# Finding each row's first edge: the count over leaf keys on ScalarE by summed signs, beside VectorE's count inside the gathered leaves

### What is the reference?

```python
x = x + _L0_gnn_ref(_layernorm(x), src, dst, ...)      # attention: softmax over each row's edges
x = x + _L0_ffn_ref(_layernorm(x)[None], ...)[0]       # top-2 of 8 experts
x = x + _L1_gnn_ref(_layernorm(x), batch0, edge_index, 64, ...)
x = x + _L1_ffn_ref(_layernorm(x)[None], ...)[0]       # top-1 of 8 experts

# inside the attention, `row` is src:
s = einsum('ehd,ehd->eh', q[row], k[col])
m = segment_max(s, row);  p = exp(s - m[row])
out = segment_sum(p / segment_sum(p, row)[row] * v[col], row)
```

### Which lines change?

The count over leaf keys moves from VectorE to ScalarE. ScalarE reads the leaf keys where TensorE left them (`pf`, in PSUM), so the copy to `leaves` goes. It takes the sign of (key + 0.5 - row), which is never zero, and sums the 512 signs with the same instruction's accumulator; the sum is 512 minus twice the number of keys below, so the leaf is `-0.5 * sum + 512/2 - 1`, at least 0. VectorE makes the bias of each row (`row_edge`), turns ten sums at a time into leaf numbers (`pick_leaves`, three small instructions in place of two), and does the passes inside the gathered leaves. It picks the first ten leaves ahead of its first pass, the second ten right behind them and still ahead of that pass, and a further ten at each tenth pass. GpSimd's and TensorE's streams are as before.

```diff
     PER = SL // LEAF
     BATCH = 10
+    assert PER * P == LEAF
...
-        leaves = sb("leaves", [P, PER * P])
         below = sb("below", [P, 2, LEAF], BF16)
+        side = sb("side", [P, 2, LEAF], BF16)
+        row_edge = sb("row_edge", [P, NB])
...
+            @block.scalar
+            def _(act):
+                act.wait_ge(leaves_ready, 1)
+                act.wait_ge(edge_ready, 1)
+                for b in range(NB):
+                    if b >= 2:
+                        act.wait_ge(counted, b - 1)
+                    nc.scalar.activation(side[:, b % 2, :], pf[:], ACT.Sign, bias=row_edge[:, b:b + 1],
+                                         accum_out=ahead[:, b:b + 1]).then_inc(counted, 1)
+
             @block.vector
             def _(dve):
                 link = chained(dve, chain)
                 link(nc.vector.tensor_copy(first[:], rows[:].rearrange("p (j l) -> p j l", l=LEAF)[:, :, 0]))
                 nc.vector.tensor_tensor(spread[:], ident[:].unsqueeze(1).to_broadcast([P, PER, P]),
                                         first[:].unsqueeze(2).to_broadcast([P, PER, P]), ALU.mult).then_inc(spread_ready, 1)
-                dve.wait_ge(leaves_ready, 1)
-                link(nc.vector.tensor_copy(leaves[:], pf[:]))
                 dve.wait_ge(made, 1)
+                nc.vector.tensor_scalar(row_edge[:], row_no[:], -1.0, 0.5, ALU.mult, ALU.add).then_inc(edge_ready, 1)
+
+                def pick_leaves(n):
+                    at = slice(n * BATCH, (n + 1) * BATCH)
+                    dve.wait_ge(counted, (n + 1) * BATCH)
+                    link(nc.vector.tensor_scalar(leaf[:, at], ahead[:, at], -0.5, LEAF / 2 - 1.0, ALU.mult, ALU.add))
+                    link(nc.vector.tensor_scalar(leaf[:, at], leaf[:, at], 0.0, None, ALU.max))
+                    nc.vector.tensor_copy(leaf_int[:, at], leaf[:, at]).then_inc(leaf_ready, 1)
+
+                pick_leaves(0)
                 for b in range(NB):
-                    if b >= 2:
-                        dve.wait_ge(counted, b - 1)
-                    nc.vector.tensor_scalar(below[:, b % 2, :], leaves[:], row_no[:, b:b + 1], None, ALU.is_lt,
-                                            ALU.add, accum_out=ahead[:, b:b + 1]).then_inc(counted, 1)
-                    if b % BATCH == BATCH - 1:
-                        dve.wait_ge(counted, b + 1)
-                        at = slice(b + 1 - BATCH, b + 1)
-                        link(nc.vector.tensor_scalar(leaf[:, at], ahead[:, at], -1.0, 0.0, ALU.add, ALU.max))
-                        nc.vector.tensor_copy(leaf_int[:, at], leaf[:, at]).then_inc(leaf_ready, 1)
-                for b in range(NB):
+                    if b % BATCH == 0 and b // BATCH + 1 < NB // BATCH:
+                        pick_leaves(b // BATCH + 1)
                     dve.wait_ge(gathered[b % RING], b // RING * 16 + 16)
                     if b >= 2:
                         dve.wait_ge(searched, b - 1)
```

More of the change, by code:

```diff
@@ L515, in row_starts @@
         leaves_ready = st.sem("rs_leaves_ready")
+        edge_ready = st.sem("rs_edge_ready")
         counted = st.sem("rs_counted")
```

### What did one profiled run look like?

The page is one execution under the profiler, slowest core; times in us unless marked ns, Lnnn a source line. Parts: engine busy times, 40 slices in busy tenths (PEclk is TensorE's granted clock), DMA queues, the critical chain, the costliest instruction groups (busy, mean ns, idle before and its releaser), DMA issues. The chain is left out here.

```text
span 5721.6 us, 65773 instructions
## 1 busy us (share of the span) xinstructions
PE 3772.0 (66%) x15212; PEld 2665.9 (47%) x15213; DVE 3878.9 (68%) x5855; ACT 2014.0 (35%) x7614; POOL 2607.6 (46%) x2633
## 2 busy tenths in 40 slices
PE   5455075566666666666666664478986655797998
PEld 2232065344444444444444442365554655334887
DVE  6888787688888888888888765672222799703111
ACT  1111000455555555555555442333332010222332
POOL 0000358777777777777777655403442300001332
PEclk9777555688888888888888766679998577897999
DMA  3001211888888888888888997431112300400111
GB/s 103 34 34 54 92 31 52 251 242 241 241 242 240 242 241 240 242 241 241 242 240 241 200 179 175 139 128 46 55 53 74 122 0 0 143 14 23 49 53 32
DMA packets 362247, 788.16 MB, mean 138 GB/s; under 512 B 61955, under 2 KB 207536, under 8 KB 361517
## 3 DMA queue, kind: packets, MB, share of 16 engines
q0 software_dynamic: 187264, 597.05, 38.4%
q1 hardware_dynamic: 174900, 190.14, 9.7%
HBM read 641.84 MB, written 146.06 MB: 138 GB/s over the span
## 5 line engine op out<-in xcount | busy, mean ns | idle before, releaser
L1034 POOL DMA_INDIRECT at_kv<-kv_table,at_index x1920 | 1814.5, 945 | 667.1 <-issue 553.1
L1067 PE MATMUL at_sums<-at_weighted,ident 128*128 128x264 f32 x3840 | 1344.3, 510 | 872.0 <-DVE at_weighted L1175 872.0
L1067 PEld LDWEIGHTS at_sums<-at_weighted,ident 128*128 128x128 f32 x3840 | 900.9, 246 | 1285.6 <-DVE at_weighted L1175 1072.1
L1119 ACT ACTIVATE at_state<-at_state,at_fade 128x33 f32<-128x33 f32 x3840 | 870.6, 310 | 142.0 <-DVE at_state L1185 142.0
L1156 DVE TENSOR_TENSOR at_product<-at_kv,at_query 128x1024 f32<-128x1024 f32 x480 | 586.2, 1221 | 299.5 <-DMA at_kv<-kv_table,at_index 295.7
L1163 DVE TENSOR_REDUCE at_score<-at_product 128x32 f32<-128x1056 f32 x480 | 601.4, 1253 | 49.4
L1175 DVE TENSOR_TENSOR at_weighted<-at_kv,at_power 128x1056 f32<-128x1056 f32 x480 | 598.8, 1248 | 0.0
L1058 PE MATMUL at_query<-q_all,ident 128*128 x960 | 354.8, 458 | 88.4 <-PEq L887 76.6
L1110 ACT ACTIVATE at_power<-at_gap 128x32 f32<-128x32 f32 x480 | 96.5, 201 | 864.9 <-DVE at_gap L1169 864.9
L1058 PEld LDWEIGHTS at_query<-q_all,ident 128*128 128x128 f32 x960 | 236.3, 246 | 149.6 <-issue 89.3
L1727 POOL IOTA routed_slots_node<- 128x50 f32 x1 | 0.2, 173 | 666.3 <-ACTq L1724 666.3
(11 more groups left out here) (574 smaller groups left out, 6324.8 us busy)
## 6 DMA issues: line engine op xcount, KB each, us to landing
part_states<-at_state SPq DMA_DIRECT2D x480, 136.0 KB, 3.5
at_kv<-kv_table,at_index POOLq DMA_INDIRECT x1920, 4.0
kv_table<-qkv_kv SPq DMA_DIRECT2D x50, 260.0 KB, 2.1
xn<-mixture_y SPq DMA_DIRECT2D x12, 896.0 KB, 8.5
mixture_w<-in_L_ffn_W SPq DMA_DIRECT2D x16, 512.0 KB, 8.7
routed_wd<-in_L_ffn_Wd SPq DMA_DIRECT2D x8, 1024.0 KB, 11.9
extra_states<-at_empty SPq DMA_DIRECT2D x1, 6800.0 KB, 35.6
jr_more<-extra_states SPq DMA_DIRECT2D x7, 952.0 KB, 6.9
```

Source lines behind the costliest of these rows:

```text
L1034: nc.gpsimd.indirect_dma_start(kv[:, u, j, :], None, kv_dram, bass.IndirectOffsetOnAxis(ap=index[:, u, j:j + 1], axis=0)).then_inc(gathere ...
L1067: last = nc.tensor.matmul(to, ident[:], weighted[:, u % RING, j, :], start=(j == 0), stop=(j == QUAD - 1))
L1119: last = nc.scalar.activation(state[:, u % SLOTS, at], state[:, (u - 1) % SLOTS, at], ACT.Copy, scale=fade[:, u % RING, h:h + 1])
```

### What were the times without the change?

| what | value |
|---|---|
| time, median of 3 | 5721.67 us (5721.58 to 5724.18) |
| the profiled execution's own time | 5723.76 us |
| its span | 5721.6 us |
| busy in the span: TensorE / VectorE / ScalarE / GpSimd | 66% / 68% / 35% / 46% |
| `row_starts` in the span, first to last VectorE instruction | 571.8 to 675.8 us |
| VectorE / ScalarE / GpSimd busy, 571.7 to 676 us | 74.3 / 0.0 / 47.6 us |

### What happened to the run time?

Change in run time: -0.38%.

| what | before | after |
|---|---|---|
| time, median of 7 (lowest to highest) | 5721.67 us (5716.91 to 5724.18) | 5699.44 us (5691.52 to 5710.28) |
| ratio after / before | | 0.9962, 95% interval 0.9951 to 0.9973 |
| span of the profiled execution | 5721.6 us | 5689.8 us |
| stage `row_starts`, first VectorE instruction to end of last pass | 571.78 to 675.44: 103.66 us | 572.78 to 654.66: 81.88 us |

The change made the program 22.2 us faster by the medians (15.4 to 28.0 us by the interval). In the traces the stage itself became 103.66 - 81.88 = 21.78 us shorter.

A forecast was written before the change was run, and what follows sets the result against it. GpSimd's gather issue bounds the stage: fifth gather at 590.5 us, 45 more at 1.285 us to 648.3, plus 5.15 gives 653.5 against 675.4, saving 21.9 us. Predicted program time 5700 us, range 5695 to 5707.

The forecast's parts named there:

- The stage is paced by GpSimd's gathers: Stage `row_starts`: after the fifth gather, 45 more follow at 1.285 us each, GpSimd's own pace (0.94 gather, about 0.3 issue).
- ScalarE's pass with the accumulator: Leaf counts on ScalarE: 0.70 us a pass, from 0.583 us for 128x512 in PSUM, with the accumulator on top.
- The wait for twenty counts: VectorE picks the second ten leaves before its first pass, so the fifth gather goes at 590.5 us instead of 588.0.
- The table load for the sign: Before ScalarE's counts: the load should pass while ScalarE waits for the leaf keys; no size given.
- The way in which it could have been slower: ScalarE passes over 2.1 us outlast the old stage; at 2.3 us, about 5736 us; chance of slower 0.02.

### Why was the prediction right?

The main cause: before the change GpSimd issued four gathers and then stood still for 24.46 us, until VectorE had made all 50 leaf counts and could begin to free the four buffers. After the change that wait is 2.85 us, and nothing else in the stage moved by as much as 1 us. The stage went from 103.66 to 81.88 us, 21.78 us less, and the program became 22.2 us faster (ratio 0.9962, 0.9951 to 0.9973).

- **The stage is paced by GpSimd's gathers, once they may run.** The prediction took 1.285 us for each from the trace before, and 45 of them behind the fifth. After the change they took 1.294 us each. It called this pace GpSimd's own. That step is 3% off: the two parts that it named, 0.94 us and about 0.3 us, make 1.24 us and not 1.285, and with eight buffers in place of four the pace was 1.250 us. So the ring of four adds 0.044 us to each gather, which the profile books as issue. It didn't matter for the forecast, which took the pace from the trace before, with the same ring.
- **The gain is the overlap, not the second engine.** With ScalarE counting but VectorE waiting for all 50 counts, the stage took 101.73 us, 1.9 us less than before, and the program's time stayed (ratio 0.9994, 0.9985 to 1.0004). With the new order and no ScalarE at all, the stage took 85.21 us, so reordering alone brought 18.5 of the 21.8 us, and the program was faster by a ratio of 0.9974 (0.9963 to 0.9986). ScalarE's part on top of the order is 3.3 us. Of these, 2.6 us are in the 45 intervals from the fifth gather to the last, where VectorE alone needed 1.33 us for a block as long as it had leaf counts to make (60.86 us in place of 58.23), 0.9 us come ahead of the fifth gather, and behind the last gather VectorE alone was 0.2 us shorter.
- **ScalarE's pass with the accumulator.** The prediction took 0.70 us, from a row of 0.583 us for a pass without one. Fifty passes start 0.662 us apart. By the Trainium skill ("ScalarE: Activation LUTs", section "What ACT_TABLE_LOAD costs") a pass over 512 elements with a bias from memory takes about 280 + 0.833 x 512 = 706 ns, an estimate from its figures; the first such pass here took 0.69 us in the trace, so the trace agrees. The page's overlap of about 93 ns between passes would give 0.61 us from start to start; the measured distance is 0.662 us, here with an accumulator read between two passes, and that decides. The row that the prediction started from, 0.583 us, stood for a pass without an accumulator; the 0.12 us that it added were an estimate, 0.04 us too much.
- **The wait for twenty counts.** The prediction put the fifth gather at 590.5 us, 2.5 us later than GpSimd could issue it. It went at 591.36 us in a stage that began 1.00 us later, so at 590.36. That it agrees within 0.2 us is luck, as two errors cancel: the first pass inside a leaf began at 589.86 us, 0.7 us earlier than predicted when the stage's later start is taken off (twenty passes at 0.662 us take 0.76 us less than at 0.70), and from that pass's end to the gather were 0.75 us where the prediction had 0.1. The term itself is shown: when the second ten leaves were picked behind the first four passes, the gap of 2.85 us ahead of the fifth gather fell to 0.30 us, and the stage to 79.76 us.
- **The table load for the sign** was to pass unseen while ScalarE waited. It didn't happen at all: the trace after has the same table loads as the one before, none of them in this stage.
- **The way in which it could have been slower**, passes on ScalarE of over 2.1 us each, was a factor of three away from the 0.662 us measured.
- **How close the total came.** The stage's saving was forecast as 21.9 us and measured as 21.78. The program was forecast at 5700 us, and its median is 5699.44 us. The second agreement is in part luck, since seven executions of the changed kernel ranged from 5691.52 to 5710.28 us. The stage in the traces is the stronger evidence.

### What carries over to other kernels?

Where two rounds run one behind the other on one engine, and the second one frees the buffers of a third engine's transfers, look at how long that third engine stands still; the gain of interleaving is that wait, not the work moved. Try the new order on the same engine first: here it brought 85% of the stage's gain without a second engine, because two of VectorE's passes (1.33 us) take hardly longer than one gather (1.29 us). Then look for what the first transfers still wait for: picking a batch later or doubling the ring took another 2.1 and 4.6 us off the stage.

### What did the runs show of the hardware that was not expected?

**A stage far behind the change moved by 15 us, and TensorE's granted clock moved with it.** From the last VectorE multiplication of the attention stage to the last `jr_second` addition of the stage that joins its parts took 258.7 us before and 244.2 us after, though the code is the same. These are 70 us of that stage before, after, and with the second ten leaves picked later:

```profile
3641.00:3711.00 70.00, 57.28 (x267) 46.68 (x266) 59.53 (x188) 38.42 (x85) 18.36 (x19) 0.78 0.52 157
```

```profile
3625.00:3695.00 70.00, 52.53 (x297) 42.59 (x296) 63.93 (x206) 41.67 (x93) 18.12 (x18) 0.95 0.59 179
```

```profile
3619.00:3689.00 70.00, 58.16 (x266) 47.83 (x266) 58.80 (x186) 38.34 (x85) 18.30 (x19) 0.76 0.53 158
```

TensorE's granted clock has a mean of 0.78, 0.95 and 0.76 there, between its levels of 0.50 (1.2 GHz) and 1.0 (2.4 GHz), and the trace has 267, 297 and 266 matmuls. The same matmul of this stage took 464 ns in the mean before and 406 ns after:

```profile
L1387 PE MATMUL jr_banks<-jr_w,jr_turned 128*128 128x256 f32 x196 | 64.7, 464 | 0.0
```

```profile
L1400 PE MATMUL jr_banks<-jr_w,jr_turned 128*128 128x256 f32 x196 | 54.9, 406 | 0.0
```

Over all six traces the time of the stage goes with this clock, here as its mean from 130 us behind that last multiplication to the end of the stage:

| kernel | granted clock | the joining stage, us |
|---|---|---|
| second ten leaves picked later | 0.76 | 259.5 |
| before | 0.79 | 258.7 |
| eight buffers | 0.82 | 253.0 |
| VectorE alone | 0.87 | 251.1 |
| no overlap | 0.96 | 245.1 |
| after | 0.97 | 244.2 |

Kernels with and without the gain stand at both ends, so nothing here ties it to the change: the kernel without overlap, whose program time is that of before, has the fast clock. Each row is a single execution. The attention stage ahead of it took 4.6 us longer in this one execution of after, which makes 14.5 - 4.6 = 9.9 of the 10 us that the span lost beyond the changed stage. The 18.8 us over which the kernel after ranged in seven executions are of the same size; that the clock made them isn't shown. What makes the clock come out differently stays open here. The Trainium skill ("TensorE: Matmul & The Clock Gate", Part 1, "What's actually happening") says that the same kernel runs a different number of matmuls at the lower level from run to run, counted there at the kernel's start; no run here shows whether that is what happens in this stage.

**The durations in ScalarE's records grow, the work doesn't.** The 50 equal sign passes have these durations, shortest, median and longest, by the view of their tile:

```profile
L548 ACT ACTIVATE rs_side<-rs_pf,rs_row_edge x50: 678/834/1000, 575.9 to 608.3; 128x512 bf16<-128x512 f32 x50
L548 ACT ACTIVATION_READ_ACCUMULATOR rs_side<-rs_pf,rs_row_edge x50: 192/355/521, 576.4 to 608.9; 128x1 f32 x50
```

In the timeline the duration rises from pass to pass, from 0.68 to 1.00 us, while the starts stay (608.30 - 575.86) / 49 = 0.662 us apart. For such a chain the distance of starts is the cost; the median of 0.834 us would be 26% too much. Why the durations grow wasn't looked into.

**From the end of a VectorE pass with an accumulator to the gather that waits for it took 0.75 us.** The first pass inside a leaf ended at 590.61 us and the gather that waited for it began at 591.36; with VectorE alone it was 0.76 us (591.22 to 591.98). The conversion to integer leaf numbers ended at 583.27 us and its gather began at 583.57, 0.30 us later. What makes the difference wasn't tried.
